# Linear layer: the head sums of token tiles 0 and 2 go to a PSUM bank

## The chip, the cores and the metric

The kernel runs on the 8 cores of one Trainium2 chip. Every core computes two of the 16 sequences by the same program, and no core waits for another. The metric is the device time of the slowest core in microseconds (us), as the median of the runs. TensorE multiplies matrices, VectorE (DVE) and ScalarE (ACT) work elementwise, GpSimd (POOL) takes a part of the elementwise work, and SyncE (SP) starts the DMAs. DVE and ACT can read and write PSUM, where TensorE puts its results; in this kernel POOL works on SBUF alone.

## The reference, cut to what matters

Six layers are chained, each adding to x (16 x 512 tokens, 128 wide): an attention feed-forward layer, a causal attention, the feed-forward layer again, an FP4 gated layer, the linear layer of the change, and the FP4 layer again. In the linear layer the sums run over the 16 heads of one token, not over tokens:

```
fq = elu(q) + 1;  fk = elu(k) + 1            # (batch, head, token, 8)
kv    = einsum('bhnd,bhne->bnde', fk, v)     # per token, summed over the heads
qkv   = einsum('bhnd,bnde->bhne', fq, kv)
k_sum = fk.sum(axis=1)
qk    = einsum('bhnd,bnd->bhn', fq, k_sum)
attn  = qkv / (qk[..., None] + 1e-06)
x = q_x + attn @ wo + bo
return x + (gelu(_ln(x) @ fc_w + fc_b) @ proj_w + proj_b)
```

## The kernel before, in words

The first three layers (attention_layers) take about 358 us of the span; the two FP4 layers and the linear layer between them (fp4_and_linear_layers) take the rest. There each core works on its two sequences, called batches 0 and 1 in the linear layer, in four tiles of 128 tokens each, with the tokens on the partitions.

The attention of one token tile is four instructions and no matmul, since each token has its own small matrix. The first product (`multiply1`, L1485) multiplies the key features with the values, which carry a ninth column of ones, into `prod`, 9 x 8 x 16 = 1152 numbers per token. The head sum (`sum1`, L1838) adds over the 16 heads into `kv`, 72 numbers. The second product (`multiply2`, L1493) multiplies the query features with `kv`, repeated for every head, into `prod` again. The second sum (`sum2`, L1845) adds over the feature dimension into `att_sums`.

DVE does all the sums. DVE makes both products of tiles 0 and 2, POOL those of tiles 1 and 3. POOL also adds the features together (`features`, L1563), takes the roots of the layer norms (L1558), adds the small constant to the denominators (L1571) and divides (`divide`, L1578). After the division TensorE transposes the attention, ACT copies it out, TensorE multiplies it with `wo` (`l_out`, L1985, L1986), and DVE adds it to the normalised x (`l_add_attention`, L1856) and takes the statistics of the second layer norm. The MLP follows on TensorE and ACT (L1998, L1703, L2010).

The order on every engine is written out by hand in the tables STAGE2_DVE, STAGE2_POOL, STAGE2_ACT and STAGE2_PE, and each engine takes its instructions strictly in that order; semaphores tie the engines together. For the attention, DVE's table has (step:batch.tile; x1:0 is the addition of batch 0, shift:1.1 prepares batch 1's normalisation, which ACT starts from):

```
    l_apply:1 z_stats:1 mult1:0.0 sum1:0.0 mult1:0.2 mult2:0.0 sum1:0.1 shift:1.1 sum2:0.0 sum1:0.2-3 mult2:0.2
    sum2:0.1-3 mult1:1.0 invert:0 sum1:1.0 mult1:1.2 mult2:1.0 sum1:1.2 x1:0 sum1:1.1 shift:0.2 mult2:1.2 sum1:1.3
    sum2:1.2 sum2:1.1 sum2:1.0 sum2:1.3 invert:1 x1:1 shift:1.2 l_x:0 q_stats:2 ...
```

POOL's table has there `mult1:0.1 features:0.3 mult1:0.3 mult2:0.1 mult2:0.3 features:1.0-1 den:0 features:1.2 divide:0 mult1:1.1 features:1.3 mult1:1.3 l_scale:0.2 mult2:1.1 mult2:1.3 x_plus:0 den:1 divide:1`.

The eight PSUM banks of this part are gate, up, hT, down, turn, out and a pair. The FP4 layers write the gate and up products of even token tiles to `ps_gate` and `ps_up` and those of odd tiles to the pair; the hidden product (L1772) reads them. The linear layer uses the pair, down, turn and out. From the last even tile of the first FP4 layer to the first gate matmul of the second, nothing touches `ps_up`. On TensorE, `take(bank, semaphore, value)` waits until the last reader of a bank is done, and notes the next.

Of the kernel before, what the change touches and what calls it, by code (L numbers as in the profile page):

```python
# [21 lines left out]
NB = BATCHES // CORES  # L22
NT = SEQ // P
H, DH = 16, 8
HG = 4
NG = H // HG
EW = DH + 1
# [118 lines left out]


GATE_UP_BANKS = (("gateup",), (0, 1))
XB, HB, MCH = NT * D // QB, FF // QB, MLP // P
Q_LAG = 2  # L150
ROW_LOADS, COL_LOADS = 8, 8
# [54 lines left out]
def macaron(nc,  # L206
# [6 lines left out]
    with ExitStack() as ctx:  # L213
# [25 lines left out]
        def clear():  # L239
# [3 lines left out]
            with nc.Block() as block:  # L243
                @block.gpsimd
                def _(pool):
                    first = numbers[0]
                    for here, after in zip(numbers, numbers[1:] + [None]):
                        if after != here + 1:
# [7 lines left out]
                         (L1_ffn_w_gate, L1_ffn_w_up, L1_ffn_w_down), wT, wdT, x_loaded)  # L256
        clear()
        fp4_and_linear_layers(nc, env, qx, wT, wdT, out, stored,
                              (L1_attn_ln1_w, L1_attn_ln1_b, L1_attn_wq, L1_attn_bq, L1_attn_wk, L1_attn_bk,
                               L1_attn_wv, L1_attn_bv, L1_attn_wo, L1_attn_bo, L1_attn_ln2_w, L1_attn_ln2_b,  # L260
# [1124 lines left out]
def fp4_and_linear_layers(nc, env, qx, wT, wdT, out, stored, l_weights):  # L1385
# [10 lines left out]
    with ExitStack() as ctx:  # L1396
        def sb(name, shape, dt=F32):
            return ctx.enter_context(nc.sbuf_tensor(f"s2_{name}", shape, dt))

        def sem(name):  # L1400
            used.append(ctx.enter_context(nc.semaphore(f"s2_{name}")))
            return used[-1]

        def ps(name):
            return ctx.enter_context(nc.psum_tensor(f"s2_{name}", [P, SEQ], F32))


        ps_gate, ps_up, ps_hT, ps_down = ps("gate"), ps("up"), ps("hT"), ps("down")
# [6 lines left out]
        for name in ("xn", "y", "m", "q"):  # L1415
# [13 lines left out]
        gateup_pe, silu_done, h_done = sem("gateup_pe"), sem("silu_done"), sem("h_done")  # L1429
# [15 lines left out]
        below, e, r = sb("below", [P, 2, 2 * D]), sb("e", [P, NT, 2 * D]), sb("r", [P, NT, 2 * D])  # L1445
        f = [sb(f"f{i}", [P, NT, 2, 1, D]) for i in range(NB)]
        va = [sb(f"va{i}", [P, NT, EW, 1, H]) for i in range(NB)]
        prod = [sb(f"prod{i}", [P, EW * DH * H]) for i in range(NT)]
        kv = [sb(f"kv{i}", [P, 1, EW, DH]) for i in range(NT)]
        sums = sb("att_sums", [P, NT, H, EW])  # L1450
        den, rden = sb("den", [P, NT * H, 1]), sb("rden", [P, NT * H, 1])
        att = sb("att", [P, NT * D])
# [10 lines left out]
        mult1_done, kv_done, mult2_done, out_done = (  # L1463
            [sem(f"{name}{i}") for i in range(NT)] for name in ("mult1_done", "kv_done", "mult2_done", "out_done"))
# [442 lines left out]
        def _(pe):  # L1907
# [3 lines left out]
            def take(bank, semaphore, value):  # L1911

                if bank in free:
                    pe.wait_ge(*free[bank])
                free[bank] = (semaphore, value)
# [11 lines left out]
            def q_gate_up(n, t):  # L1927
                j = NT * n + t
                for name in GATE_UP_BANKS[t % 2]:
                    take(name, h_done, j + 1)  # L1930
                pe.wait_ge(qx["T_done"], n + 1)
                for bank, m in ((gate_banks[t % 2], 0), (up_banks[t % 2], 1)):
                    last = pe.matmul(bank[:, 0:FF], qx[f"T{n % 2}"][:, t * P:(t + 1) * P],  # L1933
                                     wT[:, m * FF:(m + 1) * FF], start=True, stop=True)
                last.then_inc(gateup_pe, 1)
# [25 lines left out]
            def l_qkv(n, t):  # L1961

                take(t % 2, v_done, NT * n + t + 1)
                if n == 0 and t == 0:
                    pe.wait_ge(permuted, 3)
                    pe.wait_ge(bias_done, 16 * BIASES)
                    pe.wait_ge(ones_done, 1 + NB)
                pe.wait_ge(zT_done, n + 1)
                bank = ps_pair[t % 2]
                pe.matmul(bank[:, 0:3 * D], xnT[:, t * P:(t + 1) * P],  # L1970
                          wqkv[:, :, :].rearrange("p i d -> p (i d)"), start=True, stop=False)
                pe.matmul(bank[:, 0:3 * D], ones[:, :], bias[:, 0:3 * D], start=False, stop=True).then_inc(qkv_pe, 1)
# [42 lines left out]
            for step, n, t in steps(STAGE2_PE):  # L2015
                if step == "q_xT":
                    q_turn_x(n)
                if step == "gateup":
                    q_gate_up(n, t)
                if step == "hT":  # L2020
                    q_turn_h(n, t)
                if step == "down":
                    q_down(n, t)
                if step == "zT":
                    l_turn_z(n)
                if step == "qkv":
                    l_qkv(n, t)
                if step == "attT":
                    l_turn_att(n)
                if step == "wo":  # L2030
                    l_out(n)
                if step == "z2T":
                    l_turn_z2(n)
                if step == "fc":
                    l_fc(n, t)
                if step == "proj":
                    l_proj(n, t)
# [26 lines left out]
```

## Time and profile before

| what | value |
|---|---|
| median of 3 runs | 514.73 us (514.46 to 515.26) |
| the profiled execution, its own time | 516.32 us |
| its span, slowest core (core 3) | 514.3 us |
| spans of the 8 cores | 509.9 to 514.3 us |
| busy over the span | DVE 413.7 us (80%), PE 372.1 (72%), ACT 310.8 (60%), POOL 176.0 (34%) |
| first products L1485, 4 on DVE, 4 on POOL | 7.8 us, 12.6 us |
| second products L1493, 4 on DVE, 4 on POOL | 8.3 us, 12.6 us |
| sums L1838 and L1845, 8 each, all on DVE | 10.6 us, 10.5 us |

The profile is one execution. In its rows an instruction's time runs from its start to its end, so a time in which it is held up inside counts as busy. "Idle before" is the time in which its engine had nothing running, with what ended it.

### The profile page before, as it was taken

The numbers are of one execution on the slowest core, as the hardware profiler recorded it, in microseconds if no ns is written. First come the engines' busy times: TensorE is split into PE (matmuls) and PEld (weight loads), VectorE is DVE, ScalarE is ACT, GpSimd is POOL, SyncE is SP. The second block draws the span as 40 slices with busy tenths as digits, with TensorE's granted clock in tenths as the row PEclk, the third lists the DMA queues.
The fourth block names the chain that finished last, engine by engine and source line by source line (L and its number), as shares of the span: only waits on it lengthen the run. The fifth ranks groups of instructions, "written<-read, shape, count | busy, mean of one in ns | idle before, by whom it ended". The sixth has DMA issues, their size and how long they took to land. (4 is left out here: it accounts for less than half of the span.)

```text
span 514.3 us, 6835 instructions; the slowest of 8 cores (509.9 to 514.3 us)
## 1 busy us (share of the span) xinstructions
PE 372.1 (72%) x2023; PEld 165.0 (32%) x2023; DVE 413.7 (80%) x928; ACT 310.8 (60%) x797; POOL 176.0 (34%) x244
## 2 busy tenths in 40 slices
PE   2338878868799978899978788735475646587576
PEld 1222222311145444443322222123355113265345
DVE  4989899979898829965999999876986699745983
ACT  1108999888839660689989989933233423342242
POOL 7812000112015431353012010033544689813553
PEclk9757999969899999999999999985597555688778
DMA  4445410002410233034104500000100000000001
GB/s 114 103 116 161 140 46 1 2 1 82 140 46 4 75 84 112 3 84 134 52 0 106 163 1 1 2 0 16 46 2 1 0 0 0 0 3 0 0 1 41
DMA packets 18158, 24.19 MB, mean 47 GB/s; under 512 B 3751, under 2 KB 15402, under 8 KB 17258
## 3 DMA queue, kind: packets, MB, share of 16 engines
q1 hardware_dynamic: 18122, 23.76, 16.7%
q8 instruction: 16, 0.26, 0.2%
q14 instruction: 20, 0.16, 0.1%
HBM read 16.74 MB, written 6.82 MB: 46 GB/s over the span
## 5 line engine op out<-in xcount | busy, mean ns | idle before, releaser
L603 ACT ACTIVATE exps<-ring,f_negmax 128x512 f32<-128x512 f32 x256 | 173.0, 784 | 15.3 <-DVE f_negmax L792 14.0
L792 DVE TENSOR_REDUCE f_negmax<-ring 128x1 f32<-128x512 f32 x256 | 157.0, 676 | 15.4 <-PE ring L988 15.2
L988 PE MATMUL ring<-qs,ks 125*128 125x512 bf16 x256 | 85.8, 399 | 29.5 <-ACT exps L603 26.9
L603 ACT ACTIVATION_READ_ACCUMULATOR exps<-ring,f_negmax 128x1 f32 x256 | 77.9, 304 | 0.0
L999 PE MATMUL f_av<-exps,f_vs 128*32 128x512 f32 x512 | 67.5, 624 | 5.7 <-POOL f_vs L524 5.7
L524 POOL TENSOR_TENSOR f_vs<-f_v,f_inv 128x64 f32<-128x64 f32 x32 | 9.4, 294 | 141.8 <-DVE f_inv L799 141.8
L988 PEld LDWEIGHTS ring<-qs,ks 125*128 125x128 bf16 x256 | 21.7, 97 | 109.2 <-ACT exps L603 96.3
L878 DVE TENSOR_REDUCE a_mx<-ring 128x1 f32<-128x384 f32 (+3 forms) x88 | 50.0, 630 | 7.2 <-PE ring L1017 7.0
L1015 PE MATMUL ring<-ks,qs 125*128 125x128 bf16 (+3 forms) x128 | 29.5, 312 | 3.5 <-DMA qs<-scratch_q 1.9
L1636 ACT ACTIVATE s_hm<-s_hm,s_minus_magic 128x352 f32<-128x352 f32 x16 | 9.4, 589 | 27.1 <-DVE s_hm L1766 26.9
L1943 PE MATMUL s_hT<-ident,s_hq 128*128 128x128 f32 (+1 forms) x48 | 11.2, 359 | 16.1 <-ACT s_hqT L1645 8.7
L1034 PE MATMUL ring<-qs,ks 128*128 128x512 bf16 (+3 forms) x128 | 22.0, 301 | 0.5 <-DMA qs<-a_mrows 0.3
L1017 PE MATMUL ring<-mask_qk,identb 128*128 128x128 bf16 (+2 forms) x88 | 22.2, 252 | 0.0
L999 PEld LDWEIGHTS f_av<-exps,f_vs 128*32 128x32 f32 x512 | 12.2, 111 | 31.1 <-issue 18.8
L620 ACT ACTIVATE xnT<-ring 128x512 f32<-128x512 f32 x6 | 3.7, 623 | 28.6 <-PE ring L971 28.6
L674 ACT ACTIVATE a_expsA<-ring 128x512 f32<-128x512 f32 x32 | 16.9, 600 | 6.5 <-PE ring L1034 6.4
L1550 POOL TENSOR_TENSOR s_hq<-s_hy,s_h_scale 128x352 f32<-128x352 f32 x16 | 12.8, 799 | 16.0 <-issue 11.5
L1015 PEld LDWEIGHTS ring<-ks,qs 125*128 125x128 bf16 x128 | 11.4, 101 | 20.7 <-issue 4.7
L1952 PE MATMUL s_down<-wdT,s_hqT 128*128 128x128 f32 (+1 forms) x96 | 16.9, 331 | 0.9 <-ACT s_hqT L1645 0.6
L674 ACT ACTIVATE a_expsB<-ring 128x512 f32<-128x512 f32 x32 | 16.6, 615 | 1.1 <-PE ring L1034 1.1
L512 POOL TENSOR_TENSOR parts_q<-rest_q,parts_q 128x512 bf16<-128x512 f32 x6 | 6.9, 1158 | 29.6 <-DVE parts_q L777 29.6
L1952 PEld LDWEIGHTS s_down<-wdT,s_hqT 128*128 128x128 f32 (+1 forms) x96 | 16.0, 246 | 2.8 <-ACT s_hqT L1645 1.2
(248 smaller groups left out, 751.2 us busy)
## 6 DMA issues: line engine op xcount, KB each, us to landing
ks<-scratch_k SPq DMA_DIRECT2D x36, 96.0 KB
qs<-scratch_q SPq DMA_DIRECT2D x36, 96.0 KB
ks<-scratch_k SPq DMA_DIRECT2D x18, 192.0 KB
qs<-scratch_q SPq DMA_DIRECT2D x18, 192.0 KB
scratch_k<-parts_k SPq DMA_DIRECT2D x6, 384.0 KB, 3.7
scratch_q<-parts_q SPq DMA_DIRECT2D x6, 384.0 KB, 5.2
scratch_q<-parts_q SPq DMA_DIRECT2D x6, 256.0 KB, 5.2
x<-in_L_attn_x SPq DMA_DIRECT2D x2, 256.0 KB, 3.9
```

The lines of the kernel that those rows point to most:

```text
L603: act.activation(pt[q % NBUF][:, j, i * SEQ:(i + 1) * SEQ], bank("f_scores", n, r), ACT.Exp, bias=f_negmax[:, r % 16:r % 16 + 1], accum_ou ...
L674: act.activation(buffers[gi % len(buffers)][:, first:first + heads, :].rearrange("p j t -> p (j t)"), bank("a_scores", n, sl), ACT.Exp, sc ...
L792: dve.tensor_reduce(f_negmax[:, r % 16:r % 16 + 1], bank("f_scores", n, r), AX.X, ALU.max, negate=True).then_inc(f_max_done, 1)
L878: dve.tensor_reduce(a_mx[:, g % 2, t, first:first + heads], bank("a_max", n, sl)[:, 0:heads * width].rearrange("p (h w) -> p h w", w=width ...
L988: pe.matmul(dst, ks[b][0:MROW, h, kb * P:(kb + 1) * P], qs[b][0:MROW, h, :], start=True, stop=True).then_inc(f_sc_pe, 1)
L999: last = pe.matmul(f_av[VW * j:VW * (j + 1), :], f_vs[q][:, i, j, :], pt[b][:, j, i * SEQ:(i + 1) * SEQ], start=(q == 0 and i == 0), stop= ...
L1015: pe.matmul(dst[:, k * width:(k + 1) * width], qs[n][0:MROW, h, t * P:(t + 1) * P], ks[n][0:MROW, h, 0:width], start=(k == 0), stop=False)
L1017: last = pe.matmul(dst[:, 0:heads * width].rearrange("p (h w) -> p h w", w=width)[:, :, t * P:width], identb[:, :], mask_qk[:, :].unsqueez ...
L1034: last = pe.matmul(dst[:, at:at + SEQ - begin], ks[n][:, h, kb * P:(kb + 1) * P], qs[n][:, h, begin:SEQ], start=True, stop=True)
L1550: pool.tensor_tensor(blocks(hq[t]), blocks(hy[t]), over(h_scale[t][:, :, :], HB), ALU.mult).then_inc(h_quantised, 1)
L1943: last = pe.transpose(ps_hT[0:rows, c * P:(c + 1) * P], hq[t][:, c * P:c * P + rows], ident[:, :])
L1952: last = pe.matmul(ps_down[:, t * D:(t + 1) * D], hqT[t % 2][0:rows, c * P:(c + 1) * P], wdT[0:rows, c * D:(c + 1) * D], start=(c == 0), s ...
```

## The change

The head sums of tiles 0 and 2 are written to the bank `ps_up` (72 columns for each tile) in place of their SBUF tiles. Since POOL is not involved with these two tiles, the sum and the second product of them are both DVE's. The SBUF tiles of the old sums stay allocated. No instruction is added, removed or moved on any engine. TensorE gets two waits: the first projection of the linear layer waits until the even tiles of the first FP4 layer have been read from `ps_up`, and the first gate matmul of the second FP4 layer waits for batch 1's second products of both tiles.

```diff
 GATE_UP_BANKS = (("gateup",), (0, 1))
+PSUM_SUMS = (0, 2)
@@ the tiles of the linear layer
         kv = [sb(f"kv{i}", [P, 1, EW, DH]) for i in range(NT)]
+        for i, t in enumerate(PSUM_SUMS):
+            kv[t] = ps_up[:, i * EW * DH:(i + 1) * EW * DH].rearrange("p (o e d) -> p o e d", o=1, e=EW)
         sums = sb("att_sums", [P, NT, H, EW])
@@ q_gate_up, on TensorE
                 for name in GATE_UP_BANKS[t % 2]:
                     take(name, h_done, j + 1)
+                if n == NB and t == 0:
+                    for tile in PSUM_SUMS:
+                        pe.wait_ge(mult2_done[tile], NB)
                 pe.wait_ge(qx["T_done"], n + 1)
@@ l_qkv, on TensorE
                 take(t % 2, v_done, NT * n + t + 1)
                 if n == 0 and t == 0:
+                    pe.wait_ge(h_done, NB * NT - 1)
                     pe.wait_ge(permuted, 3)
```

## Rows read from the trace of the kernel before

**Rows 1.** The cores: span of each and mean granted clock of TensorE.
```profile
core 0: 512.9 us, clock 0.854
...
core 3: 514.3 us, clock 0.857
```

**Rows 2.** Core 3 by slices: busy (count) of PE, PEld, DVE, ACT, POOL; clock; DMA.
```profile
412.00:416.00 4.00, 0.00 (x0) 0.00 (x0) 4.00 (x3) 0.00 (x0) 3.92 (x2) 0.50 0.00 0
432.00:436.00 4.00, 3.22 (x11) 1.89 (x10) 4.00 (x3) 0.00 (x0) 3.92 (x3) 0.50 0.00 0
```

**Rows 3.** DVE on core 3 in order of time: start, duration, instruction, idle before.
```profile
411.91 1.87 DVE L1493 TENSOR_TENSOR s_prod<-s_f,s_kv 128x1152 f32<-128x1152 f32 x1
...
414.97 1.30 DVE L1831 SCALAR_TENSOR_TENSOR s_l_shift<-s_l_mv,s_l_rstd 128x4 f32<-128x4 f32 x1
416.20 1.34 DVE L1845 TENSOR_REDUCE s_att_sums<-s_prod 128x144 f32<-128x1152 f32 x1
...
419.98 1.34 DVE L1493 TENSOR_TENSOR s_prod<-s_f,s_kv 128x1152 f32<-128x1152 f32 x1
...
425.11 1.35 DVE L1485 TENSOR_TENSOR s_prod<-s_f,s_va 128x1152 f32<-128x1152 f32 x1
...
430.54 3.77 DVE L1493 TENSOR_TENSOR s_prod<-s_f,s_kv 128x1152 f32<-128x1152 f32 x1
434.24 1.34 DVE L1838 TENSOR_REDUCE s_kv<-s_prod 128x72 f32<-128x1152 f32 x1
435.50 0.67 DVE L1856 TENSOR_TENSOR s_x<-s_out_bank,s_normed 128x512 f32<-128x512 f32 x1
...
438.94 1.35 DVE L1493 TENSOR_TENSOR s_prod<-s_f,s_kv 128x1152 f32<-128x1152 f32 x1
...
441.48 5.25 DVE L1845 TENSOR_REDUCE s_att_sums<-s_prod 128x144 f32<-128x1152 f32 x4
```

**Rows 4.** POOL on core 3 in order of time, the same columns.
```profile
412.65 3.60 POOL L1485 TENSOR_TENSOR s_prod<-s_f,s_va 128x1152 f32<-128x1152 f32 x1
...
420.14 3.67 POOL L1493 TENSOR_TENSOR s_prod<-s_f,s_kv 128x1152 f32<-128x1152 f32 x1 [1.30 <-DVE s_kv L1838]
...
425.46 1.59 POOL L1563 TENSOR_TENSOR s_f<-s_e,s_r 128x256 f32<-128x256 f32 x1 [0.96 <-ACT s_e L1684]
...
428.33 1.08 POOL L1578 TENSOR_TENSOR s_att<-s_att_sums,s_rden 128x512 f32<-128x512 f32 x1
429.36 3.74 POOL L1485 TENSOR_TENSOR s_prod<-s_f,s_va 128x1152 f32<-128x1152 f32 x1
...
434.97 2.62 POOL L1485 TENSOR_TENSOR s_prod<-s_f,s_va 128x1152 f32<-128x1152 f32 x1
437.77 1.03 POOL L1558 TENSOR_TENSOR s_l_rstd<-s_l_vare,neg_half 128x4 f32<-128x4 f32 x1 [0.18 <-DVE s_l_vare L1741]
439.04 6.30 POOL L1493 TENSOR_TENSOR s_prod<-s_f,s_kv 128x1152 f32<-128x1152 f32 x2 [0.23 <-DVE s_kv L1838]
```

**Rows 5.** Single lines and groups: minimum/median/maximum ns; groups: busy us, mean ns.
```profile
L1772 DVE TENSOR_TENSOR s_h<-s_silu,s_up x8: 461/510/522, 357.9 to 497.4; 128x352 f32<-128x352 f32 x8
...
L1780 DVE SCALAR_TENSOR_TENSOR s_hy<-s_hm,s_hy x16: 514/526/1139, 367.2 to 506.6; 128x352 f32<-128x352 f32 x16
L792 DVE TENSOR_REDUCE f_negmax<-ring 128x1 f32<-128x512 f32 x256 | 157.0, 676 | 15.4 <-PE ring L988 15.2
L1345 DVE TENSOR_REDUCE xq_amax<-s_x_xn 128x32 f32<-128x512 f32 x3 | 2.1, 686 | 0.1
```

**Rows 6.** TensorE in order of time, the first three of core 3, the last of core 0.
```profile
434.94 0.28 PE L1986 MATMUL s_out_bank<-s_bias,s_ones 3*128 3x128 bf16 x1
...
453.21 5.47 PE L2010 MATMUL s_down<-s_wproj,s_gT 128*128 128x128 f32 x32
...
471.89 1.51 PE L1933 MATMUL s_gate<-wT,xq_T 128*128 128x352 f32 x2 [0.78 <-ACT xq_T L1624]
...
455.08 3.84 PE L2010 MATMUL s_down<-s_wproj,s_gT 128*128 128x128 f32 x32
```

## The prediction

> **What bounds the kernel now.** I read the cores first [rows 1]: the eight spans lie within 4.4 us of each other, the latest is core 3 with 514.3 us, and all the other rows but one are that core's. Then the linear layer's attention, about 404 to 447 us, slice by slice [rows 2]: in 412 to 416 us and in 432 to 436 us DVE is busy for all of the 4.00 us and POOL for 3.92, while TensorE does nothing in the first of them. The stretch is bound by DVE and POOL. Then the two engines' instructions in order of time [rows 3, 4], where the reader should compare equal instructions. The same 128x1152 product takes DVE 1.35 us or 3.77 us, and POOL 2.62 us or 3.6 to 3.74 us. Each long one overlaps a product of the other engine: DVE's second product of batch 1, tile 0 starts at 430.54 us under POOL's first product (429.36 + 3.74 = 433.10) and ends 1.21 us behind it, at 434.31; POOL's first product of batch 0, tile 3 starts at 412.65 us under DVE's second product (411.91 + 1.87 = 413.78) and takes 3.60. So a product of DVE with both inputs in SBUF and a product of POOL do not run together: whoever comes later waits for the whole of the other. DVE's reductions and the addition at 435.50 us (0.67 us, one input in PSUM, while POOL runs 434.97 + 2.62 = 437.59) wait for nobody, nor does POOL for them.
>
> **What the change removes.** The head sums of tiles 0 and 2 become a PSUM operand of four DVE products, one input in SBUF and one in PSUM. The best row for that form is the hidden product of the FP4 layer, SBUF times PSUM, whose eight instances on the very bank used here took 461 to 522 ns [rows 5]: none is stretched. A neighbour of the same size with both inputs in SBUF takes 526 ns in the median and up to 1139. So I price all four at 1.35 us [rows 3], whatever POOL does, and POOL's partners at 2.61.
>
> First batch. (1) The second product of tile 0 goes from 1.87 to 1.35. More than that, POOL's first product of tile 3 no longer waits for it: 412.65 + 2.61 = 415.26 instead of 416.25, a gain of 0.99. (2) DVE's tiny shift at 414.97 us is 1.30 us long for 128x4 elements: two SBUF inputs again, waiting for that POOL product. It ends at 415.28 instead of 416.27. Everything behind it on DVE is back to back, and ACT's normalisation of batch 1 starts from it, so **1.0 us** is gained here and no more: the 0.52 of (1) lies under the shift's wait. (3) POOL's second product of tile 3 goes from 3.67 to 2.61 and ends near 421.7 instead of 423.81. That buys nothing: DVE comes to its sum only after two other sums, near 422.9, and the first product of batch 1 at 425.11 follows the sums. (4) From there POOL's features at 425.46 (1.59 us, held by DVE's first product, which stays in SBUF and keeps its wait), the denominators and the division at 428.33 all move by 1.0.
>
> Second batch. (5) The second product of tile 0 at 430.54 goes from 3.77 to 1.35: 2.42 us off DVE, the largest single piece. With the 1.0, DVE would come to the addition of the output projection (x1 of batch 0) at 435.50 - 3.42 = 432.08. What is late next is TensorE: the projection's last matmul ends at 434.94 + 0.28 = 435.22 [rows 6], and its start hangs on the division, so it moves by 1.0 only, to 434.22. DVE is strictly in order, so all that stands behind the addition waits too. The addition starts near 434.25 instead of 435.50: **1.25 us**, and 2.17 of the 3.42 turn into a new wait of DVE for TensorE. (6) POOL's own relief is no use either. Its first product of tile 1 ends at 432.10, the features of tile 3 then need the 0.66 that they took from DVE's release to the next product (434.31 to 434.97), and the first product of tile 3 ends at 432.10 + 0.66 + 2.61 = 435.4 instead of 437.59. But the scale at 437.77 waited for DVE's variance, which is 1.25 earlier, at 436.5. (7) The second product of tile 2 at 438.94 was already 1.35. POOL's pair at 439.04 (6.30 us) loses the 1.1 it waited there, but DVE still has one sum and then four sums of 5.25 us to do, from 441.48 to 446.73; the last of these starts near 445.4, where POOL's pair also ended (445.34). Now only DVE binds, so the 1.25 stays 1.25, and the division, attention transpose, projection and all of the last FP4 layer follow it.
>
> **What the change adds.** Two waits on TensorE. The one ahead of the first projection asks for seven hidden products, where the bank taken on the line above already asks for eight: nothing. The one ahead of the first gate matmul of the second FP4 layer asks for products that end near 440 us; that matmul starts at 471.89 and is waiting for ACT's copy then [rows 6], so some 30 us cover it. If that cover were gone, TensorE's gate matmuls and the whole last layer would wait behind it.
>
> Unknown is what PSUM costs in itself. Reading: 510 ns against 526 in the medians of the products, 676 ns (PSUM) against 686 (SBUF) for reductions of 512 elements [rows 5], so -0.02 to 0. Writing 72 results to PSUM has no row: from below the same -0.02, since nothing excludes a shorter way out; from above I let the fixed part of a reduction double. That part is what is left of 1.34 us at 1152 elements with the slope from 512 to 1152: 1.34 - 1152 x (1.34 - 0.686) / 640 = 0.16 us. Three changed instructions stand on the path: the sum and the product of tile 2 of batch 0, and the product of tile 2 of batch 1. I take 0, where the reading rows are; the bounds are a gain of 0.06 and a loss of 3 x 0.16 = 0.48.
>
> The Trainium skill speaks against the change here: "Perfetto Trace Analysis", Optimizing Scalar/DVE Operations, gives VectorE about 60 ns of access overhead per instruction on SBUF and about 125 on PSUM. By that, an estimate from the page, three instructions on the path lose 0.2 us and the gain is 1.05. The rows of reads [rows 5] show no such surcharge.
>
> **The sum**: -1.0 (the shift released earlier), -0.25 (the slack that the addition had over TensorE, 435.50 - 435.22 = 0.28, less 0.03 for the start), 0 for PSUM, 0 for the waits: **-1.25 us**. Against the profiled execution, 514.3 of span and 2.0 around it, that is 516.32 to 515.07. That execution lies 1.59 above the median of the runs, 514.73; the same step gives **513.5**.
>
> **Rivals.** (a) TensorE is faster in that projection. Its four output matmul groups run there at the granted clock of 0.50, 1.2 GHz [rows 2]. At 2.4 GHz the addition would come before 434.25, until POOL binds: the scale can't start before POOL's first product ends, 435.4 instead of 437.77, a gain of 2.3 and **512.4**. For it: the burst starts anew at another moment. Against: the matmuls ahead of it keep their spacing. (b) The PSUM operand doesn't free the port and the product waits as before: no change, **514.7**. Against it stand eight instances of one form and the addition under POOL's product; for it only that the shape with a repeated operand has no row. (c) PSUM costs its bound of 0.48: the gain is 0.77 and the time **514.0**. Only the writing speaks for it, which no row shows. (d) Slower: TensorE's clock. Core 3 took 5.47 us for the 32 matmuls of the MLP's second product, core 0 only 3.84 [rows 6], since core 3's clock fell within it: 1.63 us each time. Moving all the bursts by 1.25 us redraws where the clock falls on each core, and the latest core sets the time. One more such fall makes 513.5 into 515.1, within the bound; from 2.3 us on, two of them on the latest core in most runs, it is slower: 513.5 + 3.3 = **516.8**. Against: it can fall better as well, and the spacing inside the bursts is kept.
>
> **How the numbers follow.** A measurement here tells about 0.2%, 1.03 us, from no change, so 513.70 is the edge and the forecast lies only 0.2 beyond it; the runs before spread over 0.8. Forecast 0.68, of which 0.46 falls beyond the edge and 0.22 short of it; (a) 0.10; (b) 0.09; (c) 0.08; (d) 0.05. Faster 0.56, same 0.22 + 0.09 + 0.08 = 0.39, slower 0.05. The range takes (a) at 512.4 and (b) with a little spread, 512.3 to 514.8, and leaves (d) and the tails out.
>
> **What would show it.** Right: the four DVE second products at about 1.35 us; POOL's first product of batch 0, tile 3 at 2.6; the shift at 0.8 instead of 1.30, ending 1.0 earlier against the first product of batch 0; a new idle time of DVE of about 2 us ahead of the addition, ended by TensorE; the division of batch 1 1.25 earlier against the first product of batch 0. Wrong: a second product above 2 us, no idle time ahead of the addition, reductions of tiles 0 and 2 well above 1.34, or equal gains up to the second division with a time that doesn't follow, which would be the clock.

## The result and the profile after

The changed kernel is **slower**, by little but clear of the noise: 516.95 us median (514.25 to 518.22, 20 runs) against 514.9 for the kernel before beside it, a ratio of 1.0036 with a 95% interval of 1.0025 to 1.0048, or 1.3 to 2.5 us. The forecast was 513.5 with a range to 514.8. The profiled execution took 517.99 us. In some executions the cores of one die show a lower granted clock and take longer (up to 531.1 us for the kernel before); all medians, ratios and counts of runs behind the prediction leave such executions out.

The cores of the changed kernel, span and mean granted clock of TensorE (to [rows 1]):

```profile
core 2: 509.9 us, clock 0.856
core 3: 511.9 us, clock 0.863
core 4: 512.9 us, clock 0.857
...
core 7: 516.0 us, clock 0.851
```

Two things have to be read apart here: the attention, where the change is, and what comes behind it. First the attention on core 3, DVE in order of time (to [rows 3]):

```profile
406.09 1.36 DVE L1488 TENSOR_TENSOR s_prod<-s_f,s_va 128x1152 f32<-128x1152 f32 x1 [1.63 <-POOL s_f L1566]
...
409.74 3.75 DVE L1488 TENSOR_TENSOR s_prod<-s_f,s_va 128x1152 f32<-128x1152 f32 x1 [0.90 <-POOL s_f L1566]
413.41 1.34 DVE L1496 TENSOR_TENSOR s_prod<-s_f,s_up 128x1152 f32<-128x1152 f32 x1
...
415.94 0.84 DVE L1834 SCALAR_TENSOR_TENSOR s_l_shift<-s_l_mv,s_l_rstd 128x4 f32<-128x4 f32 x1
...
420.49 1.34 DVE L1496 TENSOR_TENSOR s_prod<-s_f,s_up 128x1152 f32<-128x1152 f32 x1
...
430.95 1.35 DVE L1496 TENSOR_TENSOR s_prod<-s_f,s_up 128x1152 f32<-128x1152 f32 x1
432.22 1.35 DVE L1841 TENSOR_REDUCE s_up<-s_prod 128x72 f32<-128x1152 f32 x1
435.66 0.69 DVE L1859 TENSOR_TENSOR s_x<-s_out_bank,s_normed 128x512 f32<-128x512 f32 x1 [2.09 <-PE s_out_bank L1993]
...
439.13 1.35 DVE L1496 TENSOR_TENSOR s_prod<-s_f,s_up 128x1152 f32<-128x1152 f32 x1
...
441.66 5.12 DVE L1848 TENSOR_REDUCE s_att_sums<-s_prod 128x144 f32<-128x1152 f32 x4
...
453.16 0.69 DVE L1859 TENSOR_TENSOR s_x<-s_out_bank,s_normed 128x512 f32<-128x512 f32 x1 [5.09 <-PE s_out_bank L1993]
...
457.15 0.69 DVE L1866 TENSOR_TENSOR x<-s_down,s_x_plus 128x512 f32<-128x512 f32 x1 [0.45 <-PE s_down L2017]
```

POOL on the same core (to [rows 4]):

```profile
414.15 2.61 POOL L1488 TENSOR_TENSOR s_prod<-s_f,s_va 128x1152 f32<-128x1152 f32 x1
...
420.64 2.63 POOL L1496 TENSOR_TENSOR s_prod<-s_f,s_kv 128x1152 f32<-128x1152 f32 x1 [1.30 <-DVE s_kv L1841]
...
428.74 1.07 POOL L1581 TENSOR_TENSOR s_att<-s_att_sums,s_rden 128x512 f32<-128x512 f32 x1
...
437.96 1.03 POOL L1561 TENSOR_TENSOR s_l_rstd<-s_l_vare,neg_half 128x4 f32<-128x4 f32 x1 [1.07 <-DVE s_l_vare L1744]
439.22 5.21 POOL L1496 TENSOR_TENSOR s_prod<-s_f,s_kv 128x1152 f32<-128x1152 f32 x2 [0.23 <-DVE s_kv L1841]
```

All four second products of DVE take 1.34 or 1.35 us now, and POOL's products under them 2.6. The first product of tile 2 at 409.74, whose inputs both stay in SBUF, keeps its 3.75 us: it took the same in the kernel before, on all cores. The addition of batch 0 stands idle for 2.09 us for TensorE, as forecast. To compare executions that begin at different times I count from the first product of batch 0 (here 406.09). The changed kernel adds batch 0's attention at +29.57 and batch 1's at +47.07. The kernel before, on its core 3, three rows that stand for the same count:

```profile
404.60 1.36 DVE L1485 TENSOR_TENSOR s_prod<-s_f,s_va 128x1152 f32<-128x1152 f32 x1 [1.77 <-POOL s_f L1563]
...
453.10 0.69 DVE L1856 TENSOR_TENSOR s_x<-s_out_bank,s_normed 128x512 f32<-128x512 f32 x1 [5.09 <-PE s_out_bank L1986]
458.71 0.69 DVE L1863 TENSOR_TENSOR x<-s_down,s_x_plus 128x512 f32<-128x512 f32 x1 [2.08 <-PE s_down L2010]
```

With the addition at 435.50 [rows 3] that is +30.90 and +48.50. **To these two additions the attention has become 1.33 and 1.3 to 1.43 us shorter** on six cores, and 2.07 and 2.1 on cores 4 and 7.

Now what follows. I call *tail* the time from the second addition to the end of the core's span. On core 3 of before it is 514.3 - 453.10 = 61.2 us, on the other seven cores 57.9 to 58.6. In the changed kernel five cores have 58.8 to 59.1, and cores 0, 4 and 7 have 60.7, 60.0 and 63.1. Core 7, the latest, on DVE:

```profile
406.56 1.36 DVE L1488 TENSOR_TENSOR s_prod<-s_f,s_va 128x1152 f32<-128x1152 f32 x1 [1.49 <-POOL s_f L1566]
...
435.39 0.69 DVE L1859 TENSOR_TENSOR s_x<-s_out_bank,s_normed 128x512 f32<-128x512 f32 x1 [1.35 <-PE s_out_bank L1993]
...
452.94 0.69 DVE L1859 TENSOR_TENSOR s_x<-s_out_bank,s_normed 128x512 f32<-128x512 f32 x1 [5.14 <-PE s_out_bank L1993]
...
460.08 0.69 DVE L1866 TENSOR_TENSOR x<-s_down,s_x_plus 128x512 f32<-128x512 f32 x1 [3.62 <-PE s_down L2017]
```

The update of x by the MLP of batch 0 stands 460.08 - 452.94 = 7.14 us behind the second addition; on core 3 above it is 3.99. It waits for TensorE. The MLP's second product in order of time, first core 3, then core 7 (to [rows 6]):

```profile
453.27 3.84 PE L2017 MATMUL s_down<-s_wproj,s_gT 128*128 128x128 f32 x32
...
453.26 6.79 PE L2017 MATMUL s_down<-s_wproj,s_gT 128*128 128x128 f32 x32
```

The same 32 matmuls, 3.84 against 6.79 us. I call this product slow from 5 us on; cores 0 and 4 have it slow too, with 5.21 and 5.19 us. The slices around them, first core 3, then core 7; columns as in [rows 2], the number to read is the clock, the third from the end:

```profile
444.00:447.00 3.00, 3.00 (x5) 1.30 (x4) 2.78 (x3) 1.06 (x3) 1.65 (x2) 0.50 0.00 0
447.00:450.00 3.00, 3.00 (x8) 1.02 (x6) 0.55 (x1) 0.57 (x1) 1.50 (x2) 0.74 0.00 0
450.00:453.00 3.00, 2.22 (x14) 1.56 (x13) 0.00 (x0) 1.76 (x3) 0.00 (x0) 1.00 0.02 5
453.00:456.00 3.00, 3.00 (x26) 2.73 (x26) 2.12 (x10) 0.00 (x0) 0.54 (x1) 1.00 0.00 0
...
444.00:447.00 3.00, 3.00 (x6) 0.92 (x4) 2.50 (x2) 1.37 (x2) 1.61 (x3) 0.70 0.00 0
447.00:450.00 3.00, 1.79 (x7) 0.72 (x6) 0.55 (x1) 0.24 (x1) 1.28 (x2) 1.00 0.00 0
450.00:453.00 3.00, 2.50 (x13) 1.59 (x13) 0.06 (x1) 1.51 (x3) 0.00 (x0) 0.94 0.02 5
453.00:456.00 3.00, 3.00 (x14) 2.75 (x14) 2.05 (x10) 0.00 (x0) 0.77 (x1) 0.50 0.00 0
456.00:459.00 3.00, 3.00 (x16) 3.00 (x16) 0.16 (x1) 1.65 (x4) 0.27 (x1) 0.50 0.01 3
```

On core 7 the clock went up to 2.4 GHz (1.00) about the middle of the MLP's first product, one slice earlier than on core 3. That product took 5.35 us there for core 3's 6.39, and TensorE then worked for only 1.79 of the 3.00 us from 447 to 450, where core 3's worked for all of them. On core 7 the clock came back to 1.2 GHz (0.50) just ahead of the second product. On core 3 it went up late and stayed.

So the latest core's account against before's latest is: the attention -2.1, the tail +1.9 (63.1 for 61.2), and a start that is 2.0 later (406.56 for 404.60). The first product starts from 403.6 to 406.6 on the eight cores here and from 403.4 to 406.4 before, so the start is scatter between cores, not the change's. What is the change's is seen over all runs: of the 160 core spans in 20 runs 27 are above 513.9 us, in 16 of the runs; of the 232 in 29 runs of the kernel before (those beside the delays below), 7 are, in 5 runs. The median core is the same, 511.7 and 511.6. A span above 513.9 is not the same as a slow second product, which only a profile shows: of the three cores that have it above (0, 4 and 7), core 7 alone is over that line.

### The profile page after: what moved, and what is told of

Its sections match the earlier page's. It is cut to its first block and busy times, and to the rows that moved or that the text cites. A ratio compares the mean times of both kernels' runs of the same rounds, so it can differ in the third digit from the quotient of the medians.

```text
span 516.0 us, 6837 instructions; the slowest of 8 cores (509.9 to 516.0 us)
## 1 busy us (share of the span) xinstructions
PE 373.6 (72%) x2023; PEld 166.0 (32%) x2023; DVE 410.4 (80%) x928; ACT 310.4 (60%) x797; POOL 171.7 (33%) x244
## 5 line engine op out<-in xcount | busy, mean ns | idle before, releaser
L989 PE MATMUL ring<-qs,ks 125*128 125x512 bf16 x256 | 84.6, 396 | 28.8 <-ACT exps L604 27.0
L604 ACT ACTIVATION_READ_ACCUMULATOR exps<-ring,f_negmax 128x1 f32 x256 | 75.0, 293 | 0.0
L1000 PE MATMUL f_av<-exps,f_vs 128*32 128x512 f32 x512 | 69.7, 643 | 5.8 <-POOL f_vs L525 5.7
L1016 PE MATMUL ring<-ks,qs 125*128 125x128 bf16 (+3 forms) x128 | 28.2, 301 | 3.9 <-DMA qs<-scratch_q 2.4
```

The source lines that it names most:

```text
L604: act.activation(pt[q % NBUF][:, j, i * SEQ:(i + 1) * SEQ], bank("f_scores", n, r), ACT.Exp, bias=f_negmax[:, r % 16:r % 16 + 1], accum_ou ...
L989: pe.matmul(dst, ks[b][0:MROW, h, kb * P:(kb + 1) * P], qs[b][0:MROW, h, :], start=True, stop=True).then_inc(f_sc_pe, 1)
L1000: last = pe.matmul(f_av[VW * j:VW * (j + 1), :], f_vs[q][:, i, j, :], pt[b][:, j, i * SEQ:(i + 1) * SEQ], start=(q == 0 and i == 0), stop= ...
L1016: pe.matmul(dst[:, k * width:(k + 1) * width], qs[n][0:MROW, h, t * P:(t + 1) * P], ks[n][0:MROW, h, 0:width], start=(k == 0), stop=False)
```

## The experiments

**Two theories.** A: nothing in the changed instructions costs anything; by arriving 1.3 us earlier, TensorE's bursts meet its clock differently, and more cores run the MLP's second product at 1.2 GHz. B: the loss is a fixed cost of the change, so that any delay only adds to it.

**Delays.** If A holds, delaying the attention and all behind it by little should not cost its own length but redraw the clock. `k` idle copies of 0.63 us stand ahead of ACT's first normalisation (k = 1, 2, 3 in the changed kernel; k = 2 in the kernel before):

```diff
+                if n == 0:
+                    act.wait_ge(l_shift_done[1], 1)
+                    for i in range(k):
+                        act.activation(gT[:, i % MCH, :], normed[:, cols(0, 0, NT)], ACT.Copy)
```

> The changed kernel with one idle copy of 512 elements (about 0.63 us, half of the pair of 1.26 us that ACT needs for two) on ACT ahead of batch 0's normalisation, so the whole attention starts about 0.63 us later and nothing inside it changes. Theory A, the clock: the attention gains 1.4 us as worked out, and the loss sits in where TensorE's granted clock falls in the output projection and MLP behind it; a later start moves these falls, so the time doesn't follow the delay: between 514.5 and 517. Theory B, the change itself makes the part behind the attention dearer: the time goes up by the delay, 516.95 + 0.63 = 517.6.

> As above with two copies, about 1.25 us, nearly the 1.4 us that the attention gained. Theory A: the matmuls behind the attention meet the clock at about the moments of the kernel before, the early fall in the MLP's second product becomes rare again, and the time comes down to that of the kernel before, 514.5 to 515.3, in spite of the delay. Theory B: 516.95 + 1.25 = 518.2.

> As above with three copies, about 1.9 us. Theory A: not on the line, the falls move on again; 515 to 517 (the kernel before with about half a us of delay). Theory B: 516.95 + 1.9 = 518.85.

> The kernel before with two idle copies on ACT at the same place, 1.25 us, nothing else changed. Theory A: its bursts meet the clock at other moments than without the delay, so the time can lie above or below 515.0 + 1.25 = 516.3, by up to 2 us. Theory B, where the clock's falls don't depend on such a shift: 516.3 within the measurement.

| kernel | time, us | ratio to before | profiled execution, us | its cores with a slow second product (of 8) | its tails, us |
|---|---|---|---|---|---|
| before (beside the delays) | 515.05 | 1 | 516.32 | 1 | 57.9 to 61.2 |
| after | 516.95 | 1.0036 [1.0025, 1.0048] | 517.99 | 3 | 58.8 to 63.1 |
| after, k = 1 | 514.84 | 0.9989 [0.9963, 1.0015] | 517.03 | 0 | 58.6 to 58.8 |
| after, k = 2 | 518.28 | 1.0053 [1.0022, 1.0084] | 516.11 | 2 | 58.3 to 60.7 |
| after, k = 3 | 520.48 | 1.0089 [1.0061, 1.0117] | 518.87 | 8 | 60.6 to 61.2 |
| before, k = 2 | 520.34 | 1.0094 [1.0063, 1.0125] | 518.98 | 5 | 58.7 to 63.1 |

The second product, one row each, of k = 1 on core 3:

```profile
453.02 3.84 PE L2021 MATMUL s_down<-s_wproj,s_gT 128*128 128x128 f32 x32
```

of k = 3 on core 0:

```profile
455.88 5.47 PE L2021 MATMUL s_down<-s_wproj,s_gT 128*128 128x128 f32 x32
```

and of the kernel before with k = 2 on core 6:

```profile
454.26 6.77 PE L2014 MATMUL s_down<-s_wproj,s_gT 128*128 128x128 f32 x32
```

A delay of 0.63 us made the changed kernel 2.1 us *faster*, which no fixed cost can do: B falls. With k = 2 the time lies on B's line (518.2), but with k = 3 it passes that line (516.95 + 1.9) by 1.6. The kernel before, which has no sum in PSUM, loses 5.3 us to a delay of 1.25. But A's own numbers were missed as well: for k = 2 I expected the time back at 514.5 to 515.3 and for k = 3 at 515 to 517, and for the kernel before at most 2 us beside 516.3. With k = 3 all eight cores had the slow product; with k = 2 two had it, in an execution 2.2 us shorter than the median. The clock is redrawn by the arrival, and I couldn't say to which side.

**Each half alone.** `PSUM_SUMS` is (0,) or (2,) in place of (0, 2).

```diff
-PSUM_SUMS = (0, 2)
+PSUM_SUMS = (0,)
```

> Only token tile 0's head sums go to PSUM (the second product of batch 0 tile 0 and of batch 1 tile 0); tile 2's stay in SBUF. Where from the first product of batch 0 to the two x1 additions the time went by the steps of the prediction: all of it by tile 0, so the x1 additions come 29.6 and 47.1 us behind that product, as in the changed kernel (30.9 and 48.5 before). If tile 2's sums carry part of the gain, they come 0.3 us or more later than that. Time: theory A (TensorE's clock is redrawn by when the bursts come, and nothing else was lost) puts the tail behind the second x1 addition at 58.5 to 59 us on most cores and 60 to 63 on some, and the time near the changed kernel's: 516 to 518. The rival B (something in the changed kernel's second half costs extra, such as the two sums held in PSUM) gives half of the loss or less: 515 to 516, with no core above 59.5.

> Only token tile 2's head sums go to PSUM. By the steps of the prediction this shortens POOL's second product of batch 0's last tile and nothing on the path: the x1 additions stay 30.9 and 48.5 us behind the first product of batch 0, as before. Theory A (clock by when the bursts come): the bursts are where they were before, so the time is the kernel before's, 514.6 to 515.4. Rival B (PSUM sums cost something in the second half): 515.5 to 516.5.

Tile 0 alone: 517.14 us, ratio 1.0050 [1.0035, 1.0065], additions at +29.66 and +47.3 to +47.4 (six of the cores), slow second products on six cores. Tile 2 alone: 515.34, ratio 1.0013 [0.9995, 1.0031], additions at +30.81 and +48.29, none slow. So tile 0 carries nearly the whole gain in the attention and the whole loss behind it; tile 2 is worth 0.1 and 0.2 us. It is not the amount of PSUM work that decides: half of the change loses no less than all of it.

**Keeping TensorE at work.** The direct test gives TensorE matmuls that nobody needs, in its idle time, on an idle bank; no other engine waits for them.

```diff
+            def fill(count, src, width):
+                for i in range(count):
+                    pe.matmul(ps_gate[:, 0:width], src[:, 0:P], src[:, 0:width], start=True, stop=True)
@@ gap: in the idle 5.4 us ahead of the MLP of batch 0
+                if step == "z2T" and n == 0:
+                    fill(2, wfc, 4 * P)
@@ att: ahead of and behind the attention's transposes of batch 1
+                if step == "attT" and n == 1:
+                    fill(1, wfc, 4 * P)
+                if step == "wo" and n == 1:
+                    fill(1, wfc, 2 * P)
```

Gap alone:

> The changed kernel with two fp32 matmuls of 128x512 into an idle bank, whose result nobody reads, in TensorE's idle 5.4 us between the output projection of batch 0 and the transposes of the MLP's input (4.1 us at 1.2 GHz by the 2.05 us of such a pair in fc; nothing waits for them). Theory A (the clock by what TensorE did before): the rise to 2.4 GHz comes earlier, ahead of the first fc product instead of inside it, on all cores; the x1 additions don't move (29.6 and 47.1). Then either it stays up through wo and proj of batch 0 (tail 58 to 59 us, time 513.5 to 515), or, because the rise came earlier, it falls earlier too and proj runs at 1.2 GHz everywhere (tail 60 to 63, time 518 to 520). Rival B (the loss is extra work elsewhere): the time stays at 517 whatever the clock does.

Gap and attention:

> As the one before it, and one idle fp32 matmul of 128x512 more behind the last fc product of batch 0 and one of 128x256 between the transposes of the attention of batch 1 and its output projection, so that TensorE has nearly no idle time from wo of batch 0 to proj of batch 0. Theory A: with TensorE kept at work the clock does not fall before proj of batch 0 has ended on any core (proj 3.8 us, tail 57.9 to 59), and the time is 513 to 514.5, below the kernel before's 515.0; the x1 additions not over 0.3 us later than in the changed kernel. Rival B (the loss is extra work elsewhere): 517 still. Rival C (fillers delay the transposes and wo of batch 1): the second x1 addition comes 0.5 to 1 us later and the time is 514.5 to 515.5.

With the gap alone: 517.69 us, ratio 1.0051 [1.0030, 1.0072], slow second products on six cores (in the shortest of the six executions, 515.29 us). The clock did rise in the gap, but was back at 1.2 GHz as the first product began (442.0 us on core 3). With both: 514.48, ratio 0.9992 [0.9974, 1.0009], none. TensorE on core 3, gap alone, and two slices (columns as above):

```profile
434.77 3.78 PE L2024 MATMUL s_gate<-s_wfc 128*128 128x512 f32 x4
...
441.84 5.55 PE L2005 MATMUL s_pair<-s_z2T,s_wfc 128*128 128x512 f32 x8 [0.96 <-ACT s_z2T L1699]
448.57 0.63 PE L1922 MATMUL s_turn_bank<-ident,s_att 128*128 128x128 f32 x4 [1.18 <-POOL s_att L1581]
...
452.69 5.21 PE L2017 MATMUL s_down<-s_wproj,s_gT 128*128 128x128 f32 x32
...
447.20:449.98 2.78, 0.82 (x5) 0.45 (x5) 0.07 (x1) 0.74 (x2) 1.07 (x1) 1.00 0.00 0
452.00:456.00 4.00, 4.00 (x21) 3.42 (x20) 2.28 (x11) 0.07 (x1) 1.04 (x1) 0.57 0.00 0
```

and with both:

```profile
434.72 3.78 PE L2024 MATMUL s_gate<-s_wfc 128*128 128x512 f32 x4
...
441.78 5.55 PE L2005 MATMUL s_pair<-s_z2T,s_wfc 128*128 128x512 f32 x8 [0.96 <-ACT s_z2T L1699]
447.18 1.02 PE L2024 MATMUL s_gate<-s_wfc 128*128 128x512 f32 x2
448.54 0.63 PE L1922 MATMUL s_turn_bank<-ident,s_att 128*128 128x128 f32 x4 [0.34 <-POOL s_att L1581]
449.00 0.60 PE L2024 MATMUL s_gate<-s_wfc 128*128 128x256 f32 x2
...
452.43 3.84 PE L2017 MATMUL s_down<-s_wproj,s_gT 128*128 128x128 f32 x32
...
447.20:449.98 2.78, 2.10 (x10) 0.93 (x8) 0.03 (x1) 0.78 (x2) 1.08 (x1) 1.00 0.02 6
452.00:456.00 4.00, 4.00 (x36) 3.68 (x34) 2.28 (x11) 0.12 (x1) 1.04 (x1) 1.00 0.00 0
```

These two cores are alike to 0.06 us down to the MLP's first product. Then one works for 0.82 of the 2.78 us up to the output projection, and its clock is at 1.2 GHz for more than half of the second product; the other has 1.6 us of useless matmuls around the transposes and works for 2.10 of the 2.78 us, and it stays at 2.4. That is theory A for this product, by intervention. Filling the gap ahead, which my expectation left open, does not help: what counts is the stretch between the MLP's first product and its second.

**How much is to be had.** The same stretch alone, with two short matmuls:

```diff
+                if step == "attT" and n == 1:
+                    fill(1, wfc, 2 * P)
+                if step == "wo" and n == 1:
+                    fill(1, wfc, 2 * P)
```

> The changed kernel with only two idle matmuls of 128x256, one ahead of the transposes of the attention of batch 1 and one behind them, and nothing in the 5.4 us gap. If it is these places that let the clock fall ahead of proj, proj of batch 0 takes 3.8 us on all cores, tail 58 to 59.8, and the time is 514.0 to 515.0. If the filled gap is needed too, some cores still fall at the second x1 addition (tail 60 to 63), time 516 to 518.

514.49 us, ratio 0.9988 [0.9979, 0.9998]: faster than the kernel before by 0.6 us, only just clear of the noise, with no core of 72 above 513.9, and 2.5 below the changed kernel. The price is 0.5 us where the clock goes up late: on three of its cores the second addition comes at +47.6.

Two more fillers hold the clock through the MLP of batch 1 (128x384 ahead of its transposes, 128x256 behind them); `fill_more` has them with gap and attention, `fill_all` with five more of 128x384 ahead of batch 1's first transposes.

> The changed kernel with all fillers of the run that filled gap and attention, and two more ahead of the MLP of batch 1 (128x384 behind proj of batch 0, 128x256 behind the transposes), where the clock fell 6.6 us after the second x1 addition and cost 1.3 us by the second update of x (16.2 us instead of 14.9). Theory A: the update stands at 14.9 us on all cores and the tail is 58 to 59, time 513 to 514. Rival: the clock only falls a little later (in the FP4 layer behind), and the time stays at 514.5.

> As the one before it, with five idle fp32 matmuls of 128x384 (8.1 us at 1.2 GHz) in the 10.9 us that TensorE idles ahead of batch 1's transposes. Theory A: the clock is up for qkv of batch 1 and perhaps for wo of batch 0, which puts the first x1 addition at 28.8 instead of 29.6 us on more cores; time 512.5 to 513.5. Rival: the earlier rise only brings the fall earlier, the x1 addition stays at 29.6, and the time is within 0.5 us of the one before it or above it.

514.45 and 514.76 us, ratios 0.9985 [0.9968, 1.0002] and 1.0004 [0.9984, 1.0025]. The second update of x stands at +14.9 on all cores, as theory A wants, and the median core is down to 509.6 and 509.5 us. The time of the slowest core does not follow, and both forecasts of theory A (513 to 514 and 512.5 to 513.5) were missed. More fillers earlier (`fill_all`) bring nothing: the first addition is at +29.58 on seven of eight cores.

The kernel before with the fillers of gap and attention, as a partner:

> The kernel before with the same four idle matmuls as the changed kernel had in the run that filled both the gap ahead of the MLP and the places around the attention's transposes. It measures what the change is worth when TensorE's clock does not fall ahead of the MLP's second product on either side. Theory A (the change gives what the steps of the prediction say, and the clock took it back): the x1 additions at 30.9 and 48.5 us again, proj of batch 0 at 2.4 GHz on all cores, and a time 1.2 to 1.6 us above the filled changed kernel's, so 515.7 to 516.1 where that had 514.5. Rival B (the change gives nothing at the end, clock or not): 514.3 to 514.7.

515.23 us, ratio 1.0010 [0.9997, 1.0022]; what its clock did is not shown. That is 0.0018 or 0.9 us above the changed kernel with these fillers, the sign of A but short of its 1.2, and with both half widths added in squares (-0.2 to 2.0 us) not clear of nothing. A better pair has the short attention fillers and the two of batch 1's MLP in both kernels:

> The changed kernel with four short idle matmuls: 128x256 ahead of and behind the transposes of the attention of batch 1, 128x384 behind proj of batch 0 and 128x256 behind the transposes for the MLP of batch 1. Theory A (the clock took the gain back, in two places): proj of batch 0 at 3.8 us and the second update of x at 14.9 us behind the second x1 addition on all cores, tail 57.4 to 59.3, and the time 513.5 to 514.5. Rival B (what is lost is not the clock's): 515 or more.

> The kernel before with the same four idle matmuls, so that the change is compared between two kernels whose clock is held alike. Theory A (the change is worth what the steps of the prediction give, once the clock is held): the second x1 addition at 48.5 us (47.1 in the changed kernel), the same tails of 57.4 to 59.3, and a time 0.8 to 1.6 us above the changed kernel's of this call. Rival B (worth nothing at the end even then): within 0.4 us of it.

The changed kernel with them: 514.53 us, ratio 0.9988 [0.9975, 1.0001] to the plain kernel before. The kernel before with them: 515.21 us, 1.0012 [0.9993, 1.0030]. **Between the two ratios lie 0.0024 of 515, 1.2 us** (0.1 to 2.4 in the same way), between the medians 0.7, and on the median core 2.0 us (509.7 and 511.75). No second product is slow in either, and the second addition is at +46.4 to +47.6 against +48.5 to +48.7. So with the second products at one clock the change does gain. The sum's 1.25 us fits, but so does nearly nothing: the interval is wide. Two cores of the filled changed kernel's profiled execution (515.9 us) show one thing that holds the slowest core up then:

```profile
core 0: 507.7 us, clock 0.869
...
core 2: 514.0 us, clock 0.817
core 3: 514.1 us, clock 0.822
```

Core 3's tail is as short as core 0's (57.4 both), but its first product of batch 0 began at 409.6 us instead of 403.2. Its granted clock was 0.81 from 54 to 108 us and from 119 to 202 us, where core 0's was 1.00: in this execution the lag comes from the layers ahead, which no filler here touches. The other executions have no profile, and what holds their slowest core up is not shown.

## Why the prediction was wrong

- **DVE's and POOL's waits for each other, (1) to (4): right.** An operand in PSUM ends the wait of DVE's product for POOL's and of POOL's for DVE's: 1.34 for 1.87, 1.35 for 3.77, POOL 2.61 for 3.60. The shift takes 0.84 for 1.30 and ends 0.98 earlier by the count (10.69 for 11.67), where 1.0 was said. The division comes 1.08 earlier. That (3) buys nearly nothing is shown by tile 2 alone, 0.1 us.
- **The second batch, (5) to (7): right.** DVE's 2.42 us turn into a wait for TensorE of 2.09 (2.17 forecast), the gain at the addition is 1.33 (1.25), and POOL's pair takes 5.21 (5.2). The four last sums gave another 0.13, 5.12 for 5.25, which I hadn't counted.
- **The price of PSUM: right at 0.** On the eight cores the sums written to PSUM take 1.30 to 1.36 us, those to SBUF 1.33 to 1.35; the products with an operand in PSUM 1.34 and 1.35, as before with both in SBUF and no wait. The surcharge on PSUM that the Trainium skill gives ("Perfetto Trace Analysis", Optimizing Scalar/DVE Operations) is not seen at this size, neither in reading nor in writing.
- **Rival (a)** came true on two of eight cores, with 0.7 us more of gain there at the addition, 2.07 in all where 2.3 was priced. These two cores then were among the three with a slow second product.
- **The step that failed** is the last clause of (7), that "all of the last FP4 layer follow it", and with it the chance of 0.05 for rival (d). The gain reached the second division and x1 on every core, and was lost in the MLP's second product right behind: 1.6 us on two cores and 3.2 on a third, and in the last layer by some tenths on the others. I had named this mechanism, its place and its price (1.63 us a fall, two falls for slower). Core 7 lost the price of two in a single one: its clock stayed down through nearly the whole product (6.79 us), where on core 0 it came back within it (5.21). What was mis-sized is how often: I asked for two falls on the latest core "in most runs" and took that for unlikely, since it can fall better as well. But the kernel before had few late cores already (7 of 232 core spans above 513.9), so a redraw had mostly room for worse; that this is why it came out worse is argued, not shown. And the metric takes the worst of eight cores: with 27 of 160 spans above 513.9, 16 of 20 runs contain one. The measured time is within 0.2 us of rival (d)'s 516.8, and the profiled execution pays (d)'s price on the latest core; the other executions have no profile, so whether they pay it in the same way is not shown.
- That a moved burst can also gain was right too: k = 1, 0.63 us later, had no slow second product at all.

Open is what fixes the moment at which the clock goes up. In the eight profiles of kernels without fillers (before, after, the four delays and the two halves, 64 cores) it rose 4.3 to 5.9 us ahead of the second addition on 38 cores, and none of these had a slow second product; it rose 6.2 to 7.7 us ahead on 26, and 25 of these had one. Why 0.63 us of delay moves all eight cores to the one side and 1.9 us all to the other, no run here says. It wasn't tried to place the burst without a delay, by another order of the steps.

## What to carry to other kernels

When a change moves a whole burst of TensorE, look at what it is followed by: if the clock of a later stretch differs between cores of the same execution, that stretch's time is not a constant of the sum, and the slowest of eight cores makes a one-in-six event the normal case. Count how near the kernel before is to its best draw before calling the redraw even. A cheap test, and here a cheap cure, is to put a matmul that nobody needs where TensorE idles just ahead of the stretch, and to compare the change on two kernels that both have it.

## What the runs showed of the hardware

- A later start of 0.63 us made the median of the changed kernel 2.1 us shorter, and 1.25 us made that of the kernel before 5.3 us longer: the effect of an arrival time is larger than the change and has no fixed sign.
- Matmuls of 1.6 us in sum whose result is thrown away just ahead of the output projection took 1.4 us off the 32 behind it (5.21 to 3.84). Matmuls of 3.78 us that ended 14 us ahead of those 32 left them slow on six of eight cores.
- A DVE instruction on 128x4 numbers with both inputs in SBUF took 1.30 us under a POOL product (in the kernel before [rows 3]) and 0.84 when it came later in that product (in the changed kernel, ending with it both times); without a POOL product the other shifts of these profiles take 0.15 to 0.17 us.
